# Turning the next list's rows ahead of this list's products in an expert layer on one core

**Profile.** One profiled execution on the slowest core, in us unless ns is written; L12 is line 12 of the kernel. 1 busy time (PEld: TensorE's weight loads), 2 busy tenths in 40 slices (PEclk: granted clock), 3 DMA queues, 4 the chain that ended last, 5 costly groups with the idle time before them and its releaser, 6 DMA issues.

```text
span 735.8 us, 11774 instructions
## 1 busy us (share of the span) xinstructions
PE 634.3 (86%) x4262; PEld 494.6 (67%) x4262; DVE 437.7 (59%) x1110; ACT 302.1 (41%) x660; POOL 180.8 (25%) x228
## 2 busy tenths in 40 slices
PE   2999999998998899999999999898899954789980
PEld 2587776685874686768786867786487643778870
DVE  3177768856537674548774145635776489466652
ACT  4556533015534374357542212542475290233330
POOL 4330005214322200121005113342200117255531
PEclk9999999999999999999999999899999976999995
DMA  8522020100000000030000006300000040011114
GB/s 221 135 79 76 2 71 1 35 10 0 1 2 0 1 1 1 22 112 28 1 2 1 17 27 227 127 2 1 1 0 2 2 143 21 22 49 55 53 41 139
DMA packets 23032, 31.86 MB, mean 43 GB/s; under 512 B 4036, under 2 KB 18613, under 8 KB 22976
## 3 DMA queue, kind: packets, MB, share of 16 engines
q1 hardware_dynamic: 20320, 26.42, 11.7%
q0 software_dynamic: 2656, 4.69, 2.3%
HBM read 23.78 MB, written 7.32 MB: 42 GB/s over the span
## 4 chain that ended last, share of the span: by engine, by line
PE 64%; DVE 16%; issue 8%; ACT 5%; DMA 3%; POOL 3%; SPq 1%; POOLq 0%; ACTq 0%; DVEq 0%
PE ps L745 17%; PE ps L725 7%; PE ps L1263 5%; PE ps L1070 3%; PE ps L919 3%; PE ps L720 2%; POOL rstd L582 2%; PE ps L1208 2%; PE ps L775 2%; PE ps L1191 2%; PE ps L864 1%; DVE yn L1633 1%; PE ps L1283 1%; PE ps L1121 1%; PE ps L951 1%
## 5 line engine op out<-in xcount | busy, mean ns | idle before, releaser
L725 PE MATMUL ps<-ident_r 128*128 128x512 f32 x450 | 153.6, 450 | 19.4 <-issue 12.9
L1696 DVE TENSOR_REDUCE neg_max<-ps 98x2 fp32r<-98x392 f32 (+3 forms) x168 | 96.1, 577 | 46.8 <-PE ps L1121 17.1
L582 POOL TENSOR_TENSOR rstd<-veps,half_neg 128x1 f32<-128x1 f32 x57 | 31.0, 551 | 327.2 <-DVE veps L1638 327.2
L725 PEld LDWEIGHTS ps<-ident_r 128*128 128x128 f32 x450 | 83.5, 203 | 37.7 <-issue 15.1
L1340 ACT ACTIVATE shared_work<-ps 128x512 f32<-128x512 f32 (+2 forms) x144 | 75.8, 531 | 75.8 <-PE ps L919 51.4
L745 PE MATMUL ps<-w_l_wqkv,yT 96*128 96x192 f32 (+3 forms) x208 | 52.2, 407 | 0.7 <-DVE yT L1672 0.7
L1263 PE MATMUL ps<-w_high,yP 128*128 x138 | 37.7, 355 | 11.1 <-issue 6.5
L745 PEld LDWEIGHTS ps<-w_l_wqkv,yT 96*128 96x128 f32 (+1 forms) x208 | 35.6, 182 | 16.2 <-issue 4.5
L919 PE MATMUL ps<-minus_r,neg_max 128*128 128x256 f32 (+1 forms) x216 | 44.4, 278 | 0.0
L1318 ACT COPY yT<-ps 96x512 f32<-96x512 f32 (+2 forms) x14 | 7.1, 523 | 75.4 <-PE ps L739 61.5
L739 PE MATMUL ps<-ident,yn 128*96 128x128 f32 (+1 forms) x88 | 17.2, 288 | 21.3 <-DVE yn L1633 17.0
(11 more groups left out here) (321 smaller groups left out, 1470.8 us busy)
## 6 DMA issues: line engine op xcount, KB each, us to landing
e_lows<-in_e_gu SPq DMA_DIRECT2D x8, 768.0 KB, 7.2
e_lows<-in_e_down SPq DMA_DIRECT2D x8, 288.0 KB, 7.3
rel_scratch<-shared_rows SPq DMA_DIRECT2D x8, 248.1 KB
y_back<-result_rows SPq DMA_DIRECT2D x4, 384.0 KB, 4.6
x_in<-in_x SPq DMA_DIRECT2D x3, 480.0 KB, 3.1
w_l_wqkv<-in_l_wqkv SPq DMA_DIRECT2D x3, 432.0 KB
w_l_w<-in_l_w SPq DMA_DIRECT2D x2, 576.0 KB, 5.7
shared_k_tok<-in_f_w SPq DMA_DIRECT2D x2, 576.0 KB, 4.8
```

Of the source, the lines that this page charges most:

```text
L582: nc.gpsimd.tensor_tensor(rstd[:, t:t + 1], veps[:, t:t + 1], half_neg[:, t:t + 1], ALU.pow).then_inc(L["rstd"].sem, 1)
L725: mm(ps[:, bank, :], ident_r[:], ident_r[:].unsqueeze(1).to_broadcast([128, 4, 128]), start=True, stop=True)
L1696: last = v.tensor_reduce(neg_max[r, i, 0:n], ps[r, S_BANKS[i % 2], c0:c0 + n * w].rearrange("p (n w) -> p n w", w=w), AX.X, ALU.min)
```

**Old kernel.**

| what | value |
|---|---|
| median of three runs | 734.59 us |
| the profiled execution's own time / its span | 737.58 us / 735.8 us |
| busy share PE / DVE / ACT / POOL | 86% / 59% / 41% / 25% |
| first `up` product of list 0 / of list 22 | 625.15 us / 709.69 us |
| last low-weight piece on VectorE ends | 623.19 us |
| gather, issue to landing: min / median / max | 2.6 / 3.5 / 4.2 us |
| scatter, issue to landing, median | 2.4 us |
| y_back (four loads of 384 KB), issue to landing, median | 4.6 us |

**Computes.**

```python
probs = jax.nn.softmax(einsum('btd,ed->bte', x, gate_w))
selected_probs, selected_idx = jax.lax.top_k(probs, 2)          # then normalised
a = einsum('btd,edh->bteh', x, gate_bank)                        # h = 384
u = einsum('btd,edh->bteh', x, up_bank)
h = silu(a) * u
y_all = einsum('bteh,ehd->bted', h, down_bank)
y = sum over the two selected experts of y_all * selected_probs
t = t + y
```

**Change tried.** In the three loops over lists `turn_rows(i + 1)`, `rows_high(i + 1)` and `rows_low(i + 1)` move to the front of the pass, and `turn_rows` waits for the low part of the list before it, since they share a PSUM bank. GpSimd's loop is as it was. The last expert's low weights move from GpSimd to VectorE. The `keep_busy` products stand between the register reads. The rows in DRAM lie so that the four rows of a partition are neighbours.

```diff
-                sp.dma_start(y_dram[r].rearrange("(t p) c -> p t c", p=128), ys[:, it]).then_inc(rows_out, 16)
+                sp.dma_start(y_dram[r].rearrange("(p t) c -> p t c", t=NAT), ys[:, it]).then_inc(rows_out, 16)
...
-                    sp.dma_start(y_back[:, it, k], res_dram[r].rearrange("(t p) c -> p t c", p=128)).then_inc(back_in[it], 16)
+                    sp.dma_start(y_back[:, it, k], res_dram[r].rearrange("(p t) c -> p t c", t=NAT)).then_inc(back_in[it], 16)
...
-            e = EXPERTS - 1
-            pool.wait_ge(cv_high, 2 * e + 2)
-            nc.gpsimd.tensor_tensor(e_lows[:, e, 0:WLOW], ... ALU.subtract).then_inc(cv_low_pool, 1)
-            pool.wait_ge(cv_low_pool, 1)
-            nc.gpsimd.tensor_tensor(down_parts(e)[:, :, 1], ... ALU.subtract).then_inc(cv_low_pool, 1)
-            pool.wait_ge(cv_low_pool, 2)
...
-            numbers = [pe.value_load(expert_of[0:1, i:i + 1], min_val=0, max_val=EXPERTS - 1) for i in range(LISTS)]
-            keep_busy(20, 7)
+            numbers = []
+            for i in range(LISTS):
+                numbers.append(pe.value_load(expert_of[0:1, i:i + 1], min_val=0, max_val=EXPERTS - 1))
+                keep_busy(2, 7)
+            keep_busy(4, 7)
 
             def turn_rows(i):
                 pe.wait_ge(y_taken[i % 4], 16 * (i // 4 + 1))
+                if i >= 1:
+                    pe.wait_ge(y_low, i)
...
             for i in range(LISTS + 2):
+                if i + 1 < LISTS:
+                    turn_rows(i + 1)
                 if i < LISTS:
                     experts[i] = up(i)
-                if i + 1 < LISTS:
-                    turn_rows(i + 1)
                 if i >= 2:
                     down(i - 2, experts.pop(i - 2))
...
             for i in range(LISTS + 1):
+                if i + 1 < LISTS:
+                    rows_high(i + 1)
                 if i < LISTS:
                     act.wait_ge(e_mm, i + 1)
...
-                if i + 1 < LISTS:
-                    rows_high(i + 1)
...
-            pieces = [(e, part) for e in range(EXPERTS - 1) for part in range(2)]
+            pieces = [(e, part) for e in range(EXPERTS) for part in range(2)]
...
             for i in range(LISTS + 2):
+                if i + 1 < LISTS:
+                    rows_low(i + 1)
                 if i < LISTS:
                     dve.wait_ge(e_silu, i + 1)
...
-                if i + 1 < LISTS:
-                    rows_low(i + 1)
                 if i >= 2:
                     results(i - 2)
...
-    e_route[:, R_TOKEN:R_TOKEN + 16] = 1 + r[:, None] + 128 * (PAIRS * NAT * k + NAT * i + t).reshape(-1)
+    e_route[:, R_TOKEN:R_TOKEN + 16] = 1 + NAT * r[:, None] + (128 * NAT * (PAIRS * k + i) + t).reshape(-1)
```

More of the change, by code:

```diff
@@ L401, in build @@
         e_loaded = [sem(f"e_loaded{e}") for e in range(EXPERTS // 2)]
-        cv_high, cv_low, cv_low_pool = sem("cv_high"), sem("cv_low"), sem("cv_low_pool")
+        cv_high, cv_low = sem("cv_high"), sem("cv_low")
         y_taken = [sem(f"y_taken{k}") for k in range(4)]
@@ L661, in _ @@
                 ln_pool(it, ln6, NAT)
-            e = EXPERTS - 1
-            pool.wait_ge(cv_high, 2 * e + 2)
-            nc.gpsimd.tensor_tensor(e_lows[:, e, 0:WLOW], e_lows[:, e, 0:WLOW].bitcast(F32),
-                                    w_high[:, e].rearrange("p j c -> p (j c)").bitcast(F32), ALU.subtract
-                                    ).then_inc(cv_low_pool, 1)
-            pool.wait_ge(cv_low_pool, 1)
-            nc.gpsimd.tensor_tensor(down_parts(e)[:, :, 1], down_parts(e)[:, :, 1].bitcast(F32),
-                                    down_parts(e)[:, :, 0].bitcast(F32), ALU.subtract).then_inc(cv_low_pool, 1)
-            pool.wait_ge(cv_low_pool, 2)
             pool.wait_ge(rows_out, 16 * PAIRS)
@@ L1292, in _ @@
                 pe.wait_ge(cv_high, 2 * e + 2)
-                pe.wait_ge(cv_low_pool, 2) if e == EXPERTS - 1 else pe.wait_ge(cv_low, 2 * e + 2)
+                pe.wait_ge(cv_low, 2 * e + 2)
             experts = {}
             for i in range(LISTS + 2):
+                if i + 1 < LISTS:
+                    turn_rows(i + 1)
                 if i < LISTS:
                     experts[i] = up(i)
-                if i + 1 < LISTS:
-                    turn_rows(i + 1)
                 if i >= 2:
```

**Predicted.** The prediction took the list loop to be bound by TensorE and equally by a ring through GpSimd, with the products inside that ring after the change. Sum: 734.6 + 15.3 - 2.8 - 1.2 = 746 us, range 737 to 753.

**After the run.** New time over old: 1.0078, so slower.

The changed kernel takes 741.05 us (median of five runs, 740.28 to 744.93) against 735.16 us of the kernel before beside it: ratio 1.0078, 95% interval 1.004 to 1.0116, so 0.8% slower, about 5.9 us; the interval does not reach 1.

The account below looks back on a forecast made before the run.

Parts of the forecast that it names:

- the ring through GpSimd: List loop before the change: scatter, gather, landing, turn, down, results, scatter; claimed as tight as TensorE, 3.82 us a list.
- The first half: List loop before the change: claimed to be bound by TensorE, at 3.82 us a list.
- the wait for the low part: List loop: TensorE's wait that the change takes away, claimed to leave about 3.45 us a list.
- The second half: List loop before the change: claimed to be bound just as tightly by scatters and gathers through GpSimd, 3.82 us a list.
- the ring at 9.6 us for two lists: Changed loop: 4.92 us scatter to turn, 0.35 turn, 4.35 up to next scatter; 4.8 a list, some 18 lists.
- the gather's time to land: Changed loop: the gather's landing inside the 4.92 us from scatter to turn, read from the last lists; 3.58 us.
- the 4.70 assumed: Changed loop, turn to next scatter: about 0.35 us for the turn, then 4.35 from the start of up.
- four lists 3.45 us each: Changed loop: gathers 0 to 4 are issued early, so four lists were claimed to run at 3.45 us.
- The start: Ahead of the loop: list 0 some 2.8 us sooner if products hide under register reads, 3.5 later if they add.
- Longer pieces in DRAM: Read-back after the loop: longer pieces in DRAM were claimed to save perhaps 1.2 us.
- The way to the other side: Loop: gathers arrive ahead of the turn, 3.45 us a list, 722 us; faster by over 0.3% got 0.08.

**Why the kernel became slower, and where the prediction missed.**

The main cause: the turn of the next list's rows (`turn_rows`) was put ahead of this list's products (`up`) on TensorE, but GpSimd still gathers those rows behind the scatter of an earlier list. Between a scatter and the turn that its following gather feeds, TensorE had a list's products to do before the change; now it has none, and the products stand inside a ring of scatter, gather, turn, products, results, scatter. TensorE waited 19.0 us for gathers (15 times) instead of 0.2 us, and the loop grew from 84.5 to 94.2 us. With the order alone put back the kernel took 734.92 us, no different from before (735.11); with two more gather buffers and the new order kept the kernel was faster than before (median 722.65 us of four runs, ratio 0.983, interval 0.974 to 0.993), the loop fell to 68.0 us and TensorE waited for no gather.

Point by point:

- The prediction said that the loop was held by TensorE and, just as tightly, by the ring through GpSimd, at 3.82 us a list. The first half held: with the old order and six buffers no gather was waited for, and a list still took 3.82 us, held by the wait for the low part of the rows that VectorE makes. The second half was too strong. In the kernel before, seven of the gathers of lists 5 to 22 landed in 3.46 to 3.74 us, and TensorE's weight loads waited for just these seven, 2.5 us together; the other eleven landed in 2.55 to 2.76 us and nothing waited for them. The last list, which the prediction read, was one of the late ones.
- It said that without the wait for the low part a list would take about 3.45 us. The wait does go, but the size was wrong: 3.12 us, measured with six buffers. The prediction took 0.37 us off, little less than the 0.43 us of idle time in front of most lists' products; products that follow on without a wait also took 1.74 us of the chain instead of 2.00.
- It put the ring at 9.6 us for two lists, 4.8 a list over 18 lists. The mechanism was right and this term was too long: these lists took 82.4 us, 4.58 each, where the terms of the prediction make 86.6. **The term that was mis-sized most is the gather's time to land, taken from the last list alone, 3.58 us.** The gathers of lists 5 to 22 landed in 2.6 to 3.7 us, with a mean of 3.0 both before and after. That shortens the two-list ring by nearly 0.6 us, so 18 lists by about 5 us. From the turn to the scatter that closes the round it took 4.38 us (664.86 to 669.24) instead of the 4.70 assumed, which takes off another 3 us; in most rounds it ran over silu and the product that VectorE makes ahead of the results, not over the down products as the prediction had it. Against that, two lists' products ran in stretches of 5 us with a granted clock of 0.66 and were 2.8 us longer together, and about 1 us is not accounted for. So part of the closeness is luck: errors of both signs.
- It gave four lists 3.45 us each. They took 11.9 us together, 1.9 less. Its figures for the loop, 18 times 4.8 and four times 3.45, also add up to 100.2 us and not to 99.9.
- The start was to come 2.8 us sooner, with the products that only keep TensorE busy hidden under the register reads. It came 3.2 us sooner, and reads and products together took 15.45 us, so most of the products hid. About 1.5 us of the gain went back in the loop: the first two lists ran in part at the lower clock, 2.84 and 2.61 us of products instead of 1.98, behind a wait of 2.8 us for VectorE.
- Longer pieces in DRAM were to save 1.2 us at the read-back. They saved nothing: the median of the four loads fell from 4.6 to 4.2 us, but the last of them, which the end waits for, landed 6.18 us after its issue instead of 5.56, and from list 22's products to the end both kernels took 26.1 us.
- The total: 746 us forecast, 741.05 measured. The loop grew by 9.7 us and not by 15.3, 5.6 us less; the read-back gave 1.2 us less, the start 0.4 us more.
- The way to the other side, gathers that arrive ahead of the turn, 3.45 us a list and 722 us, needed the two buffers more. That their median is 722.65 us is chance: the loop took 68.0 us instead of the 75.9 that 22 lists of 3.45 make, and the end took 2.3 us longer.

GpSimd's subtraction beside VectorE: the same piece took VectorE 3.97 us with it and 0.74 to 0.75 without. The Trainium skill, "GPSIMD Engine Reference", section 1, "Specifications", says that the two share their SBUF interfaces and contend where a VectorE instruction has two inputs in SBUF; these subtractions have two, and the trace agrees with its 3.97 us against 0.75.

The gather moves 128 rows of 768 bytes, 98 KB. The Trainium skill, "DMA: Bandwidth & Descriptors", section "Anatomy of one DMA — SWDGE (gpsimd) path", puts a transfer issued from GpSimd at about 2.0 us plus its bytes at 436 GB/s, which makes 2.2 us as an estimate. The measured 2.6 to 3.7 us is longer, and the measurement decides.

What stays open: why some lists' gathers land in 2.6 us and others in 3.5 us or more. It was not tried.

**What to carry to other kernels.**

Before a step is moved ahead on one engine, follow its input back to the engine that fetches it and count how many passes of the loop lie between: if the fetch is not issued earlier too, the work that used to hide its latency ends up inside a ring. Two limits of nearly equal length hide each other: here the new order alone cost 0.8%, deeper gathers alone changed nothing that could be measured, and both together took the loop from 84.5 to 68.0 us. Price such a ring with the mean of the transfers over the loop, not with the one that the end happens to show.

**What the runs showed of the hardware that was not expected.**

- Waits of TensorE of like length did not all lead to a lower clock. In the changed kernel the granted clock was 0.66 over the 5 us behind the waits that ended at 618.2, 632.8 and 642.7 us, of 2.8, 2.3 and 1.8 us; behind the later ones, of up to 1.8 us too (at 674.3 us), it stayed at 1.00. With five short products more in each pass it stayed at 1.00 behind every wait from 623 us on.
- Rows of a partition that lie together in DRAM (3 KB instead of 768 bytes) halved the packets of the plain transfers from 600 us on (3,168 to 1,632) but did not bring the last of the four read-back loads in sooner: its issue to landing was 5.56 us before and 5.8 to 6.3 us in the five kernels that have the new placing.
- Gathers and scatters took the same time with either placing of the rows: 3.5 and 2.4 us in the median from issue to landing.
